# Sink attention in a fused decoder: biases as a third TensorE product, rotary products straight from PSUM

## The chip, the cores and the metric

The kernel runs on one Trainium2 chip, on all 8 cores. Each core takes 2 of the 16 sequences (128 tokens, 256 features) through the whole decoder, with no communication between cores. The metric is the device time of one execution in microseconds (us), taken from the slowest core. Engines are named as in the profile: PE is TensorE, PEld its weight loads, DVE is VectorE, ACT is ScalarE, POOL is GpSimd, SP is SyncE.

## The reference, cut to what matters

The decoder has twelve sublayers (four layers of attention, cross attention and feed-forward), each `x = x + f(layernorm(x))`. The change lies in the seventh, the attention of layer 2, with 32 query heads, 8 key heads of 64 features, and a sink logit for each head:

```python
q = jnp.einsum('bqm,muh->bquh', hidden_states, Wq) + bq      # 256 -> 2048
k = jnp.einsum('bkm,mvh->bkvh', hidden_states, Wk) + bk      # 256 -> 512
v = jnp.einsum('bkm,mvh->bkvh', hidden_states, Wv) + bv      # 256 -> 512
q = _interleaved_rope(q, cos, sin) * SCALE
k = _interleaved_rope(k, cos, sin) * SCALE
...
combined = jnp.concatenate([scores, sink_logits], axis=-1)
probs = jax.nn.softmax(combined.astype(jnp.float32), axis=-1)
attn = probs[..., :-1].astype(hidden_states.dtype)
out = jnp.einsum('buqk,bkuh->bquh', attn, v)
return jnp.einsum('bquh,uhm->bqm', out, Wo) + bo
```

## The kernel before, in words

The program is four blocks of three sublayers with a barrier of all engines between them (line 2961). Sink attention is the first sublayer of the third block, so each engine enters it from that barrier. Each engine runs its own list of instructions in order, and the lists meet in semaphores.

After the barrier PE runs 4 small products (`keep_clock`, line 192), DVE normalises the two sequences (line 267), PE transposes them (line 285), and ACT copies them out of PSUM (line 294). Then a loop of 20 steps, written out alike for every engine, staggers these jobs:

- Steps 0 to 11: one projection piece of 128 tokens x 512 features each, in the order k, v, q0, q1, q2, q3 for the first sequence and again for the second (I write k', v', q0' to q3' for these). PE makes a piece with two products (line 2123). Pieces 0 to 7 alternate between two PSUM banks, where piece n waits for piece n-2 to be read; pieces 8 to 11 all go through the bank `p_bank`, and from piece 9 on each waits for the one before it to be read.
- DVE adds the bias into the SBUF tile `raw` (line 2245, and line 2241 for v), which frees the bank (`piece_done`). For q and k it then makes the rotary products from `raw`: one with the cosines (line 2252) and two halves with the sines (lines 2255, 2257). POOL adds these up (line 2100), PE transposes the sum three steps later (line 2132), ACT copies it out (line 2198).
- Eight units of attention (0 to 3 for the first sequence, 4 to 7 for the second), at the steps in `SLOT`: 6, 7, 9, 10, 12, 13, 14, 15. PE makes the scores (line 2143); DVE takes the maxima (lines 2266, 2270), subtracts them (lines 2274, 2276), and so frees the score banks (`moved`); ACT takes exponentials (lines 2202, 2203); DVE sums and inverts (lines 2228, 2231, 2234), which in its list stands ahead of the next unit's maxima; POOL scales (line 2106); PE transposes the probabilities (line 2154, from step 9), multiplies with v (line 2165) and with the output weights (line 2175).
- ACT's `expert.round_select` (line 373) rounds a part of a later sublayer's weights. It stands ahead of the loop and waits for that sublayer's load.

DVE's list in the loop is what matters most: at step 6 k' and unit 0; at step 7 v', the sum of unit 0, unit 1; at step 8 q0'; at step 9 q1', the sum of unit 1, unit 2; at step 10 q2', the sum of unit 2, unit 3, and then the output bias (line 2282); at step 11 q3'; at step 12 the sum of unit 3, unit 4.

## Time and profile before

| | |
|---|---|
| median of 3 runs | 630.85 us (628.35 to 632.83) |
| the profiled execution | 629.97 us |
| its span, slowest core (core 0) | 628.2 us |
| spans of the 8 cores | 621.7 to 628.2 us |
| busy share of the span: PE, PEld, DVE, ACT, POOL | 86%, 71%, 63%, 52%, 41% |
| the stage's first projection product, core 0 | 422.00 us |

The span runs from the first to the last instruction of the slowest core; the profiled execution took 1.8 us more than it. "Busy" of PE is no sign of PE at its peak, since the ends of products are modelled. The shares are means over twelve unlike sublayers, so the change is read from its own stage, from about 420 to 512 us.

### The profile page before, as it was taken

What the parts mean: (1) busy time and instruction counts of PE and PEld (TensorE: products, weight loads), DVE (VectorE), ACT (ScalarE), POOL (GpSimd) and SP (SyncE); (2) the same over time, 40 slices, a digit from 0 to 9 for tenths busy, and PEclk for the clock granted to TensorE, in tenths of its full rate; (3) what the DMA queues carried; (4) which work ended last, traced back from release to release, by engine and by line L of the source; (5) the groups of instructions that cost most, each with busy time, mean ns of one, the idle gap of its engine ahead of it and who ended that gap; (6) DMA issues with size and microseconds to landing.
All of it is one profiled execution on the core that took longest, in us unless ns stands there. A gap on an engine that the chain in (4) does not pass through costs nothing. (4 is left out here: it accounts for less than half of the span.)

```text
span 628.2 us, 10514 instructions; the slowest of 8 cores (621.7 to 628.2 us)
## 1 busy us (share of the span) xinstructions
PE 541.4 (86%) x3680; PEld 447.6 (71%) x3680; DVE 395.5 (63%) x1043; ACT 326.5 (52%) x729; POOL 259.8 (41%) x233
## 2 busy tenths in 40 slices
PE   3999977898799789988969999869778888689997
PEld 2999974554699689984447888855445567469997
DVE  2578766899355356676876544237898845465554
ACT  4877733997664465533456664311233433336663
POOL 2556534011556254404695754203243311015884
PEclk9999997799899699999999998888779998579999
DMA  8970009200380660006000006605000039300000
GB/s 259 323 262 2 2 1 316 104 1 2 104 308 2 204 207 2 2 1 235 1 2 1 2 0 220 226 1 216 1 1 0 1 128 333 159 0 2 1 3 18
DMA packets 4084, 57.33 MB, mean 91 GB/s; under 512 B 576, under 2 KB 832, under 8 KB 1856
## 3 DMA queue, kind: packets, MB, share of 16 engines
q1 hardware_dynamic: 4032, 56.66, 26.5%
q8 instruction: 30, 0.49, 0.3%
q14 instruction: 22, 0.18, 0.1%
HBM read 56.40 MB, written 0.26 MB: 90 GB/s over the span
## 5 line engine op out<-in xcount | busy, mean ns | idle before, releaser
L390 POOL TENSOR_TENSOR exact_parts<-arena,exact_parts 128x768 fp32r<-128x768 f32 x36 | 66.5, 1849 | 31.0 <-PE bank L1205 23.7
L251 POOL TENSOR_TENSOR norm_sb<-norm_sb,half_sb 128x1 f32<-128x1 f32 x24 | 13.7, 580 | 92.5 <-DVE norm_sb L216 50.9
L383 ACT ACTIVATE exact_parts<-arena 128x768 fp32r<-128x768 f32 (+1 forms) x43 | 34.5, 823 | 30.3 <-PE bank L1205 24.9
L1170 PE MATMUL bank<-exact_parts 128*128 128x256 f32 x156 | 41.1, 285 | 0.0
L1171 PE MATMUL bank<-exact_parts 128*128 128x256 f32 x156 | 40.8, 283 | 0.0
L192 PE MATMUL bank<-const_sb 128*128 128x128 f32 x148 | 23.3, 320 | 15.5 <-PEq L2961 11.1
L1271 DVE TENSOR_TENSOR exact_parts<-bank,exact_parts 128x256 fp32r<-128x256 f32 x39 | 16.5, 424 | 30.9 <-ACT exact_parts L1231 30.8
L192 PEld LDWEIGHTS bank<-const_sb 128*128 128x128 f32 x148 | 22.9, 236 | 17.0 <-issue 11.8
L490 PE MATMUL bank<-exact_parts 128*128 128x256 f32 x96 | 26.6, 297 | 6.0 <-ACT exact_parts L589 6.0
L917 ACT ACTIVATE arena<-arena 128x256 f32<-128x256 f32 x64 | 29.0, 504 | 5.1 <-DVE arena L984 5.1
L1176 PE MATMUL bank<-exact_parts 128*128 128x256 f32 x156 | 31.4, 283 | 0.0
L2106 POOL TENSOR_TENSOR arena<-arena 128x1024 f32<-128x1024 f32 x8 | 15.2, 1900 | 36.1 <-DVE arena L2234 36.1
L1171 PEld LDWEIGHTS bank<-exact_parts 128*128 128x128 f32 x156 | 29.9, 192 | 0.0
L1170 PEld LDWEIGHTS bank<-exact_parts 128*128 128x128 f32 x156 | 29.9, 192 | 0.0
L456 POOL TENSOR_TENSOR exact_parts<-arena,exact_parts 128x512 fp32r<-128x512 f32 x16 | 23.4, 1466 | 11.2 <-ACT exact_parts L589 11.2
L1472 POOL TENSOR_TENSOR exact_parts<-arena,exact_parts 128x768 fp32r<-128x768 f32 x8 | 16.2, 2029 | 28.2 <-ACT exact_parts L1603 28.2
L2123 PE MATMUL bank<-arena,xn_features 128*128 128x512 f32 x48 | 27.1, 709 | 0.9 <-ACT xn_features L294 0.5
L849 PE MATMUL bank<-const_sb,arena 128*128 128x128 f32 x128 | 21.2, 296 | 6.6 <-ACT arena L910 5.5
L984 DVE CUSTOM_DVE_ANT_0 arena<-arena 128x256 f32<-128x256 f32 x64 | 26.7, 453 | 0.0
L491 PE MATMUL bank<-exact_parts 128*128 128x256 f32 x96 | 25.7, 288 | 0.0
L642 DVE TENSOR_TENSOR exact_parts<-arena,exact_parts 128x768 fp32r<-128x768 f32 x16 | 21.9, 1367 | 4.8 <-ACT exact_parts L589 4.8
L978 DVE TENSOR_TENSOR arena<-bank,arena 128x512 f32<-128x512 f32 x32 | 21.6, 678 | 4.7 <-PE bank L833 4.7
(404 smaller groups left out, 1845.1 us busy)
## 6 DMA issues: line engine op xcount, KB each, us to landing
arena<-in_w_L0a SPq DMA_DIRECT2D x7, 1280.0 KB, 22.5
arena<-in_w_L3late SPq DMA_DIRECT2D x1, 8064.0 KB, 27.7
arena<-in_w_L2a SPq DMA_DIRECT2D x1, 6800.0 KB, 24.8
arena<-in_w_L1a SPq DMA_DIRECT2D x1, 6280.0 KB, 23.0
arena<-in_w_L1x SPq DMA_DIRECT2D x1, 6272.0 KB, 22.6
arena<-in_w_L0f SPq DMA_DIRECT2D x1, 6088.0 KB, 23.4
arena<-in_w_L1f SPq DMA_DIRECT2D x1, 3608.0 KB, 13.8
arena<-in_w_L3f SPq DMA_DIRECT2D x1, 1552.0 KB, 14.1
```

What stands on the lines that cost most here:

```text
L192: core.nc.tensor.matmul(core.bank[1][:, D:D + P], core.ident, core.ident, start=True, stop=True)
L383: self.nc.scalar.activation(exact(self.high[:, i % self.slots, :]), self.chunk(i), ACT.Copy).then_inc(self.high_done, 1)
L390: on.tensor_tensor(exact(self.low[:, i % self.low_slots, :]), self.chunk(i), self.high[:, i % self.slots, :], ALU.subtract).then_inc(self. ...
L456: nc.gpsimd.tensor_tensor(low(r, part), pairs[:, r, lo:hi], wh[:, r % SLOTS, lo:hi], ALU.subtract).then_inc(wl_vo_done, 1)
L490: nc.tensor.matmul(bank, wide(high(h // 2, part))[:, i, k, :], xh[:, k, :], start=(k == 0), stop=False)
L491: nc.tensor.matmul(bank, wide(high(h // 2, part))[:, i, k, :], xl[:, k, :], start=False, stop=False)
L917: last = nc.scalar.activation(probs[:, u % SM, half * D:(half + 1) * D], sm[:, u % SM, half * D:(half + 1) * D], ACT.Exp, bias=peak_neg[:, ...
L984: last = nc.vector.tensor_tensor_reduce(out=part, in0=part, in1=fill[:, half * D:(half + 1) * D], scale=1.0, scalar=3e38, op0=ALU.add, op1 ...
L1170: nc.tensor.matmul(banks[n], high[:, n * KD + k, :], xh[:, k, :], start=(k == 0), stop=False)
L1171: nc.tensor.matmul(banks[n], high[:, n * KD + k, :], xl[:, k, :], start=False, stop=False)
L1176: last = nc.tensor.matmul(banks[n], low[:, n * KD + k, :], xh[:, k, :], start=False, stop=(k == KD - 1))
L2123: last = nc.tensor.matmul(piece_bank(n)[:, :], xcur[:, k, i * P:(i + 1) * P], rhs[:, k, :], start=(k == 0), stop=(k == KD - 1))
```

## The change: what it does

The biases move from DVE into the projection itself. Each bias row is split into a rounded high part and the rest: ACT writes the rounded row to 64 partitions (three instructions, for k, v and q, of 512, 512 and 2048 columns), ahead of everything else that it does in the stage, and DVE replaces the lower 32 of them by the difference to the exact row (three more, before its loop). A third product for each piece multiplies them with a tile of 1/32. With that the tile `raw` is gone, the rotary products read the PSUM bank, and ACT copies v out. A bank is now read when the last rotary product is done (`parts_done`) or v is copied (`v_done`), no longer when the bias add is. `round_select` moves into ACT's step 6.

```diff
+        def bank_read(n):
+            if KINDS[n % NK] == "v":
+                pe.wait_ge(v_done, n // NK + 1)
+            else:
+                pe.wait_ge(parts_done, ROPES.index(n) + 1)
         n_tensor(pe)
+        pe.wait_ge(rows_set, 1)
...
                 if n >= SLOT[LAG_T]:
-                    pe.wait_ge(piece_done, n)
+                    bank_read(n - 1)
                 elif n >= 2:
-                    pe.wait_ge(piece_done, n - 1)
+                    bank_read(n - 2)
                 for k in range(KD):
-                    last = nc.tensor.matmul(piece_bank(n)[:, :], xcur[:, k, i * P:(i + 1) * P], rhs[:, k, :],
-                                            start=(k == 0), stop=(k == KD - 1))
-                last.then_inc(piece_made, 1)
+                    nc.tensor.matmul(piece_bank(n)[:, :], xcur[:, k, i * P:(i + 1) * P], rhs[:, k, :], start=(k == 0), stop=False)
+                pe.wait_ge(bias_done, BIASES.index(kind[0]) + 1)
+                nc.tensor.matmul(piece_bank(n)[:, :], exact(all_rows[0:2 * ROWS, :]), exact(piece_bias(kind)),
+                                 start=False, stop=True).then_inc(piece_made, 1)
...
     @block.scalar
     def _(act):
+        act.wait_ge(core.weights_loaded["L2a"], 16)
+        act.wait_ge(core.sublayer_done, s["n"])
+        for kind in BIASES:
+            lo, hi = bias_at[kind]
+            nc.scalar.activation(exact(bias_rows[0:2 * ROWS, lo:hi]), w["b" + kind][0:2 * ROWS, :], ACT.Copy).then_inc(bias_high_done, 1)
         n_scalar(act)
-        expert.round_select(act)
         for step in range(STEPS):
+            if step < NP and KINDS[step % NK] == "v":
+                i = step // NK
+                act.wait_ge(piece_made, step + 1)
+                nc.scalar.copy(v[:, i, :], piece_bank(step)[:, :]).then_inc(v_done, 1)
+            if step == SLOT[0]:
+                expert.round_select(act)
...
     @block.vector
     def _(dve):
+        nc.vector.memset(all_rows[0:2 * ROWS, :], 1.0 / ROWS).then_inc(rows_set, 1)
         n_vector(dve)
         dve.wait_ge(core.weights_loaded["L2a"], 16)
+        for j, kind in enumerate(BIASES):
+            lo, hi = bias_at[kind]
+            low_rows = slice(ROWS, 2 * ROWS)
+            dve.wait_ge(bias_high_done, j + 1)
+            nc.vector.tensor_tensor(exact(bias_rows[low_rows, lo:hi]), w["b" + kind][low_rows, :], bias_rows[low_rows, lo:hi],
+                                    ALU.subtract).then_inc(bias_done, 1)
...
-                dve.wait_ge(piece_made, n + 1)
-                if kind == "v":
-                    nc.vector.tensor_tensor(v[:, i, :], piece_bank(n)[:, :], w["bv"], ALU.add).then_inc(piece_done, 1)
-                else:
+                if kind != "v":
                     r = ROPES.index(n)
-                    nc.vector.tensor_tensor(raw[:, r % 2, :], piece_bank(n)[:, :], bias, ALU.add).then_inc(piece_done, 1)
-                    dve.wait_ge(piece_done, n + 1)
+                    dve.wait_ge(piece_made, n + 1)
...
-                    nc.vector.tensor_tensor(cos_part[:, r % 2, :].rearrange("p (a d) -> p a d", a=16), halves,
+                    nc.vector.tensor_tensor(cos_part[:, r % 2, :].rearrange("p (a d) -> p a d", a=16),
+                                            piece_bank(n)[:, :].rearrange("p (a d) -> p a d", a=16),
                                             cos.to_broadcast([P, 16, 32]), ALU.mult)
-                    out, src = eights(sin_part[:, r % 2, :]), eights(raw[:, r % 2, :])
+                    out, src = eights(sin_part[:, r % 2, :]), eights(piece_bank(n)[:, :])
```

## Rows read from the trace of the kernel before

**Rows 1.** Busy times by stretch, core 0: PE, PEld, DVE, ACT, POOL, granted clock, DMA

```profile
422.00:432.00 10.00, 10.00 (x19) 4.42 (x20) 4.47 (x9) 0.63 (x1) 1.27 (x1) 0.72 0.73 278
432.00:442.50 10.50, 9.83 (x48) 5.33 (x46) 10.36 (x17) 3.04 (x4) 5.06 (x4) 1.00 0.15 61
442.50:452.00 9.50, 6.40 (x24) 3.80 (x24) 8.67 (x18) 1.93 (x5) 3.15 (x2) 0.64 0.00 0
```

**Rows 2.** Timeline, core 0, the start: start, duration, engine, line [idle before <- releaser]

```profile
419.97 0.68 PE L192 MATMUL bank<-const_sb 128*128 128x128 f32 x4 [3.68 <-PEq L2961]
...
421.06 0.89 ACT L294 ACTIVATE xn_features<-bank 128x256 f32<-128x256 f32 x2 [8.05 <-PE bank L285]
...
422.00 9.92 PE L2123 MATMUL bank<-arena,xn_features 128*128 128x512 f32 x16 [0.47 <-ACT xn_features L294]
...
425.89 0.69 DVE L2245 TENSOR_TENSOR arena<-bank,arena 128x512 f32<-128x512 f32 x1 [5.02 <-PE bank L2123]
...
438.32 1.16 PE L2143 MATMUL bank<-arena 64*128 64x128 f32 x16
```

**Rows 3.** Timeline, core 0: DVE's rotary pieces beside POOL and without it

```profile
437.39 0.68 DVE L2245 TENSOR_TENSOR arena<-bank,arena 128x512 f32<-128x512 f32 x1
437.54 1.26 POOL L2100 TENSOR_TENSOR arena<-arena 128x512 f32<-128x512 f32 x1 [1.30 <-DVE arena L2257]
...
438.10 1.26 DVE L2252 TENSOR_TENSOR arena<-arena,const_sb 128x512 f32<-128x512 f32 x1
...
439.95 0.68 DVE L2245 TENSOR_TENSOR arena<-bank,arena 128x512 f32<-128x512 f32 x1
...
454.34 0.69 DVE L2245 TENSOR_TENSOR arena<-bank,arena 128x512 f32<-128x512 f32 x1 [0.68 <-PE bank L2123]
...
455.06 0.69 DVE L2252 TENSOR_TENSOR arena<-arena,const_sb 128x512 f32<-128x512 f32 x1
...
456.34 1.21 DVE L2228 TENSOR_REDUCE arena<-arena 128x8 f32<-128x1024 f32 x1
```

**Rows 4.** Timeline, core 0: ACT rounding a row of 512 columns, and one of 2816

```profile
430.56 0.63 ACT L373 ACTIVATE exact_parts<-arena 128x512 fp32r<-128x512 f32 x1 [8.61 <-DMA arena<-in_w_L2f]
...
554.31 2.55 ACT L373 ACTIVATE exact_parts<-arena 128x2816 fp32r<-128x2816 f32 x1 [2.89 <-DVE x_tokens L2617]
```

**Rows 5.** Timeline of PE, core 0, another sublayer: rounded products of 512 columns at half clock

```profile
105.27 0.63 PE L777 MATMUL bank<-exact_parts 128*128 128x512 f32 x1
105.70 0.63 PE L778 MATMUL bank<-exact_parts 128*128 128x512 f32 x1
```

**Rows 6.** Timeline, core 0, from unit 0 to unit 4

```profile
442.51 1.27 DVE L2266 TENSOR_REDUCE arena<-bank 128x4 f32<-128x512 f32 x2
...
445.54 2.08 PE L2143 MATMUL bank<-arena 64*128 64x128 f32 x16 [3.70 <-DVE arena L2276]
...
446.61 1.22 DVE L2228 TENSOR_REDUCE arena<-arena 128x8 f32<-128x1024 f32 x1 [0.62 <-ACT arena L2203]
...
451.58 0.68 DVE L2245 TENSOR_TENSOR arena<-bank,arena 128x512 f32<-128x512 f32 x1
...
452.31 1.98 PE L2123 MATMUL bank<-arena,xn_features 128*128 128x512 f32 x4 [0.38 <-DVE arena L2245]
...
457.91 1.24 DVE L2266 TENSOR_REDUCE arena<-bank 128x4 f32<-128x512 f32 x2
...
462.55 2.08 PE L2143 MATMUL bank<-arena 64*128 64x128 f32 x16 [3.98 <-DVE arena L2276]
...
470.49 0.69 DVE L2245 TENSOR_TENSOR arena<-bank,arena 128x512 f32<-128x512 f32 x1 [0.53 <-PE bank L2123]
...
471.21 1.64 DVE L2252 TENSOR_TENSOR arena<-arena,const_sb 128x512 f32<-128x512 f32 x1
...
475.01 1.24 DVE L2266 TENSOR_REDUCE arena<-bank 128x4 f32<-128x512 f32 x2
```

**Rows 7.** Timeline of core 2: the scores of unit 3, after PE's idle time

```profile
463.23 1.16 PE L2143 MATMUL bank<-arena 64*128 64x128 f32 x16 [3.98 <-DVE arena L2276]
```

More of the change, by code:

```diff
@@ L2062, in sink_attention @@
     xcur = core.xnT.rearrange("p k b t -> p k (b t)")
-    raw, cos_part, sin_part, turned_in = (carve(2, 512) for _ in range(4))
+    cos_part, sin_part, turned_in = (carve(2, 512) for _ in range(3))
     qT, kT, v = carve(2, 16, P), carve(2, 4, P), carve(2, 512)
@@ L2151, in _ @@
                     pe.wait_ge(pT_done, u)
+                else:
+                    bank_read(SLOT[LAG_T] - 2)
                 for e in range(2):
```

13 lines of the change are left out of this document (9 added, 4 removed).

## The prediction, made before the changed kernel ran

> **What bounds the kernel now.** The page's busy shares are means over twelve sublayers, so I went to the table of busy time by stretch first, cut at this stage's own joints, then to the timeline there. Three stretches show a bound that moves [rows 1]. From 422 to 432 PE has work all the time and DVE is busy 4.47 of 10 us: PE sets the pace, at a mean clock of 0.72. From 432 to 442.5 DVE is busy 10.36 of 10.5 us: DVE sets it, though PE too is busy 9.83. From 442.5 to 452 DVE has 8.67 of 9.5 us, while PE falls to 6.40 at clock 0.64. From unit 4 on (475 us) no projection is left, and nothing that the change touches; all terms below are shifts of the start of unit 4's maxima, 475.01 before [rows 6]. What moves it moves the end of the stage, and the end of the program, one for one: the sublayers follow each other through x.
>
> The sum is made against the profiled execution of 629.97 us (span 628.2 and 1.8 around it). That is 0.9 us under the median of 630.85; I put the shift on the median.
>
> **The start, which gets later.** After the barrier PE begins at 419.97, and ACT's first job waits until 421.06 [rows 2]. In the change ACT has first to round 512, 512 and 2048 columns. Rounding took 0.63 us for 512 columns and 2.55 us for 2816 [rows 4]: 0.83 ns per column and 0.2 fixed, so 1.9 us for 2048. That the rows are of 128 partitions and these of 64 I take as no saving. 0.6 + 0.6 + 1.9, less some overlap of one with the next, is 2.9 us; ACT leaves at about 422.9, not 421.06, and the first product starts 1.85 us late, at 423.85 (before: 422.00). Bounds: nothing, if ACT could start before the others (it cannot: the barrier), and 2.1 us with no overlap. DVE's three remainders come to 0.69 + 0.69 + 4 x 0.61, near 3.8 us by the price of a two-input row of 512 [rows 3]; they are through at about 425.3, while DVE waited until 425.89 anyway and now waits longer, so they cost nothing. Without that cover they would be 3.8 us of DVE. The fill of 64x128 delays the normalisation by 0.1 us, under ACT's 2.9.
>
> The third product of a piece: rounded products of 512 columns follow each other at 0.43 us at half clock [rows 5], so 0.21 at full. Bounds: 0.21 to 0.43 at full clock, if the change of kind costs something; I take 0.21, since the row is of just this form. Before, PE ran without a gap worth naming from 422.00 to the scores of unit 0, which ended at 438.32 + 1.16 = 439.48 [rows 2]; DVE came to them only at 442.51 [rows 6], 3.0 us later. Seven pieces lie in between: 7 x 0.21 and 0.2 more for the one at half clock, 1.7 us. So the new end of these scores is 439.48 + 1.85 + 1.7 = 443.0. DVE is no longer the bound here: a rotary piece took 2.56 us beside POOL (437.39 to 439.95) and 2.00 alone, 454.34 to 456.34 [rows 3], and without its bias add it takes 455.06 to 456.34, 1.28 us, against some 1.9 us for PE to make one (1.98 for the four records of a piece [rows 6], less the modelled tail of the last, and 0.21). Hence **unit 0 begins at 443.0, 0.5 us later than before**. The whole gain of DVE up to there (six adds of 0.7, one v, four stalls of 0.57) is used up by PE, which takes over as the bound.
>
> The stall: line 2252, SBUF on both inputs, took 1.26 us with POOL's add running and 0.69 without it [rows 3]. Line 2245, which reads PSUM, shows no such form. I take it that the new products, which read PSUM, never stall.
>
> The price of reading PSUM: the add from PSUM took 0.68 us and the product from SBUF 0.69, both of 128x512 [rows 3], so nothing. The Trainium skill, "VectorE: DVE Perf Modes", section "The TRN2 errata — SBUF-src ops pay a fixed extra latency per instruction", speaks against the change: its table gives a VectorE instruction with a PSUM source 62 cycles more than one with an SBUF source. By that table each rotary piece would take about 0.2 us longer, and with the five pieces of DVE's chain below the sum would be near 1 us higher. The rows show no such difference.
>
> **From unit 0 to unit 4.** Here I walk along DVE's list, in times of core 0.
> - Unit 0's exponentials set the sum of unit 0 (446.61, after an idle 0.62 [rows 6]): with v' gone from DVE this idle only grows. The v' add saves nothing. Shift +0.5: 447.1.
> - The sum and unit 1 take 446.61 to 451.58 [rows 6], so q0' starts at 452.1.
> - **The new wait.** Piece 9 (q1') waits for piece 8 to be read. Before, that was the add: 451.58 to PE's start at 452.31, 0.73 us [rows 6]. Now it is all three products, 1.4 us: PE starts at 453.5. Queued behind this wait on PE are the k' transposes, unit 2's scores and unit 0's probabilities; DVE stands idle for q1', since nothing of its list may pass it.
> - PE itself had been idle 3.70 us before 445.54 [rows 6] and ran at half clock after that. Now it comes to that wait at about 445.3 (443.0, v' 1.9, transposes 0.4) and is let go at 446.05, so that gap shrinks to 0.7. It then does unit 1's scores, piece 8 and the q3 transposes at full clock until 449.7, and waits 3.8 us for q0'. Gaps of 3.70 and 3.98 were both followed by scores of 2.08 us, half clock, on core 0 [rows 6]; the other cores are alike (seven such rows) but for core 2, which had the same 3.98 and kept 1.16 [rows 7]. So I take the clock as fallen. From PE's start to DVE's read a piece took 454.34 - 452.31 = 2.03 us at full clock [rows 3, 6] and 425.89 - 422.00 = 3.89 at half [rows 2]; with the third product 2.24 and 4.32. q1' is read at 457.8 (before: 454.34), and done at 459.1 (before: 456.34).
> - Sum of unit 1: 456.34 to 457.91, 1.57 us [rows 3, 6]; unit 2 begins at 460.7. Unit 2 takes 457.91 to 462.55 less 0.2 for PE's answer, 4.42: 465.1. q2' 1.28: 466.4. The sum of unit 2 and unit 3 take 4.96 as those of units 0 and 1 did: 471.4. The output bias 0.7: 472.1. q3' is there already, as PE is at full clock again by 460.3 even if this spell of half clock is as long as the last, which was at most 6.8 us (clock 0.64 over 9.5 us is half clock for 72% of it [rows 1]); 1.28: 473.4.
> - Before, q3' was late: DVE waited 0.53 for it and then stalled (1.64 instead of 0.69), from 470.49 to 473.44 [rows 6]. This is where the delay is given back.
> - Sum of unit 3, 1.57: unit 4 at 474.9. Its scores come by another way, the exponentials of unit 3, the copy and transposes of q0' and q1' and the scores themselves, 471.6 + 1.1 + 0.6 + 0.5 + 1.2: 475.1.
>
> Forecast: **+0.1 us**, no change: 631.0. ACT's v copies, 0.6 us each, and the moved `round_select`, 0.63 us, lie in idle time (ACT is busy 3.04 of 10.5 us [rows 1]); without that cover 1.8 us. POOL's list is as it was, and no DMA is moved.
>
> **Rivals.**
> - *The clock holds* before piece 9, as on core 2. q1' is done at 457.05, unit 3 at 469.3; then the clock falls where it did before (462.55, as PE has a gap of 3.4), and q3' comes at 463.25 + 7.94 + 0.3 = 471.5: 472.8 and unit 4 at 474.4. That is -0.6: 630.2. For it: rows 7. Against: seven of eight cores fell after 3.70.
> - *The clock rises late at the start* (the slower side). The mean clock of 0.72 over ten us [rows 1] is half clock for 5.6 of them, from 422.00 to 427.6, PE having run 4 warm products and the transposes just before, with 0.47 us idle in between [rows 2]. Now 2.35 us are idle there. If that costs the rise as much again, 5.6 us more at half clock, unit 0 comes 2.8 us later, and all behind it: +2.9, 633.8. It decides if the rise comes later than 429.5, as PE's scores then are what DVE waits for. The Trainium skill, "TensorE: Matmul & The Clock Gate", section "HAM oscillation — how this bites in real kernels", states that pauses between groups of products bring the throttle back and each group then starts at half rate; by that this and the fall before piece 9 would both be paid. For the other direction: a rise at the old 427.6 us would give back 0.9.
> - *DVE bounds everything*: its work shrinks by ten adds of 0.7 and two of 0.7, four stalls of 0.57 and one of 0.95, 11.6 us, and if all were on the path it would be 619.3. Against: DVE's wait of 5.02 at the start, PE's 9.83 of 10.5 us.
> - *The products still stall beside POOL*: then the change doesn't free DVE of that. Hidden up to unit 0, at q3' 0.6 us: 631.6.
>
> **How the numbers follow.** Forecast 0.45 (631.0), clock holds 0.25 (630.2), late rise 0.17 (633.8), still stalling 0.05 (631.6), DVE bounds all 0.03 (619.3), other 0.05. The cost of the third product (7 x 0.21 more at its upper bound, +1.5) and of ACT's start lie within. With the scatter of medians of three runs, 628.35 to 632.83 before, the range is 628.2 to 633.9. A measurement of this kernel can tell about 1%, 6.3 us, from no change; only "DVE bounds all", or an unforeseen stall on the other side, lies beyond it: faster 0.03, same 0.94, slower 0.03.
>
> **What would show it.** In the changed profile: the first projection product 1.7 to 2.1 us later after the barrier; DVE waiting for PE before every rotary piece up to k'; the first product 9 starting over 1.3 us after q0' is begun, and DVE idle some 2 to 4 us before q1'; cosine products of 0.7 us everywhere; unit 0 to unit 4 in 32.1 us (before 32.5). Wrong would make me: a unit 0 earlier than before relative to the barrier (55.0 us from 419.97 to 475.01), which means that ACT's prologue or the third product is cheaper than its rows; a piece 9 that doesn't wait; or units 5 to 7 changing their pace.

## The result, and the profile after

The changed kernel took 633.97 us in the median, the kernel before 631.22 us beside it, 20 executions each: a ratio of 1.0044 [1.0024, 1.0063]. It is slower by 0.44%, some 2.8 us, where 631.0 and no change were forecast, with a range up to 633.9. A later comparison of the same two gave 1.0029 [1.001, 1.0048].

In some executions the cores of one die run at a lower granted clock than the others; the ratios leave these out, and since the profiled execution of the changed kernel was one of them, its rows are read on core 5 of the other die (span 626.0 us).

The stage is compared by when it reaches its joints, counted from PE's first product after the barrier, in the median of the eight cores of one profiled execution each:

| us after PE's first product | before | changed | shift |
|---|---|---|---|
| first projection product | 2.51 | 3.64 | +1.13 |
| maxima of unit 0 | 22.31 | 24.43 | +2.12 |
| unit 1 | 27.98 | 30.12 | +2.14 |
| unit 2 | 37.70 | 41.99 | +4.29 |
| unit 3 | 45.68 | 49.17 | +3.49 |
| unit 4 | 54.47 | 57.79 | +3.32 |
| unit 7 | 74.32 | 77.27 | +2.95 |
| the next barrier's first product | 119.0 | 122.9 | +3.9 |

Core 0 of the kernel before, whose rows stand ahead of the prediction, reached unit 4 at 55.04; the other cores spread from 52.8 to 54.8. The stages ahead of this one, which the change doesn't touch, took 417.0 us up to PE's first product before and 419.3 in the changed kernel (medians of the cores); over the fourteen profiled executions this start lies between 417.0 and 421.4, so the joints say more of a kernel than the length of one whole profiled execution.

The timeline of the changed kernel, core 5, from the barrier to the first pieces (start, duration, engine, line, and in brackets the idle time ahead and what ended it) answers to [rows 2]:

```profile
416.22 0.68 PE L192 MATMUL bank<-const_sb 128*128 128x128 f32 x4 [3.68 <-PEq L2991]
416.28 2.95 ACT L2204 ACTIVATE exact_parts<-arena 64x512 fp32r<-64x512 f32 x3 [7.03 <-PEq L2991]
...
419.14 0.63 ACT L294 ACTIVATE xn_features<-bank 128x256 f32<-128x256 f32 x2
419.87 3.75 PE L2138 MATMUL bank<-arena,xn_features 128*128 128x512 f32 x4 [2.08 <-issue]
...
426.36 1.98 PE L2138 MATMUL bank<-arena,xn_features 128*128 128x512 f32 x4
428.27 0.50 PE L2140 MATMUL bank<-exact_parts 64*128 64x512 f32 x1
428.70 1.98 PE L2138 MATMUL bank<-arena,xn_features 128*128 128x512 f32 x4
428.81 0.69 DVE L2281 TENSOR_TENSOR arena<-bank,const_sb 128x512 f32<-128x512 f32 x1 [3.26 <-PE bank L2140]
...
439.43 1.16 PE L2159 MATMUL bank<-arena 64*128 64x128 f32 x16
...
440.64 1.29 DVE L2296 TENSOR_REDUCE arena<-bank 128x4 f32<-128x512 f32 x2 [0.33 <-PE bank L2159]
```

ACT's three roundings take 2.95 us and hold up the copies of L294. DVE now waits for PE ahead of rotary pieces (3.26 us at 428.81). The number that matters most is the distance of one piece from the next: 428.70 - 426.36 = 2.34 us at full clock, with a row of 1.98 for the two products as before. And unit 0's maxima come behind PE's scores at once, after 0.33 us; before, DVE came to them 3.0 us late [rows 2, 6]. The busy times by stretch (PE, PEld, DVE, ACT, POOL, granted clock, DMA share, GB/s) answer to [rows 1]:

```profile
419.90:429.90 10.00, 10.00 (x18) 3.73 (x19) 4.27 (x8) 0.59 (x1) 1.26 (x1) 0.81 0.76 307
429.90:440.60 10.70, 10.70 (x47) 5.02 (x45) 5.68 (x13) 2.75 (x5) 4.75 (x4) 1.00 0.00 1
```

In the second stretch PE is full and DVE fell from 10.36 to 5.68 us: the bound has changed engine, and PE has more to do than DVE had. The mean clock of the first is 0.81, not 0.72: half clock for 3.8 us after the first product, where it was 5.6 on core 0 of the kernel before (2.5 to 5.2 on its other cores, 2.9 to 4.9 on all cores of the changed kernel).

The same timeline from unit 1 to unit 4, again a selection of its rows, answers to [rows 6]:

```profile
449.73 0.68 DVE L2281 TENSOR_TENSOR arena<-bank,const_sb 128x512 f32<-128x512 f32 x1
451.13 3.58 PE L2138 MATMUL bank<-arena,xn_features 128*128 128x512 f32 x4 [3.37 <-DVE arena L2287]
455.18 0.69 DVE L2281 TENSOR_TENSOR arena<-bank,const_sb 128x512 f32<-128x512 f32 x1 [4.11 <-PE bank L2140]
...
465.31 1.24 DVE L2296 TENSOR_REDUCE arena<-bank 128x4 f32<-128x512 f32 x2
...
468.92 1.60 POOL L2107 TENSOR_TENSOR arena<-arena 128x512 f32<-128x512 f32 x1 [1.55 <-PE bank L2148]
468.94 1.04 ACT L2231 ACTIVATE arena<-arena 128x1024 f32<-128x1024 f32 x1
469.31 0.69 DVE L2281 TENSOR_TENSOR arena<-bank,const_sb 128x512 f32<-128x512 f32 x1
469.89 0.57 ACT L2235 COPY arena<-bank 128x512 f32<-128x512 f32 x1
470.36 0.59 ACT L2226 COPY arena<-bank 128x512 f32<-128x512 f32 x1
471.09 0.76 PE L2148 MATMUL bank<-const_sb,arena 128*128 128x128 f32 x4 [2.31 <-ACT arena L2226]
471.78 2.08 PE L2159 MATMUL bank<-arena 64*128 64x128 f32 x16
473.90 1.29 DVE L2296 TENSOR_REDUCE arena<-bank 128x4 f32<-128x512 f32 x2 [1.68 <-PE bank L2159]
```

PE starts piece 9 (451.13) 1.40 us after DVE begins q0' (449.73), at half clock after 3.37 us without work, and DVE stands idle for 4.11 us. The cosine product takes 0.69 us, beside POOL's 1.60 too (469.31). Unit 4 comes 8.6 us after unit 3 and not 7.1: ahead of it stands a chain over ACT, with a copy (L2235) between the exponentials and the copy of q0' (L2226), then the transposes, then scores of 2.08 us at half clock.

### The profile page after: what moved, and what is told of

It reads as the page before. It is cut to its first block and busy times, and to the rows that moved or that the text cites. A ratio compares the mean times of both kernels' runs of the same rounds, so it can differ in the third digit from the quotient of the medians.

```text
span 641.1 us, 10536 instructions; the slowest of 8 cores (624.4 to 641.1 us)
## 1 busy us (share of the span) xinstructions
PE 561.0 (88%) x3692; PEld 460.4 (72%) x3692; DVE 387.4 (60%) x1035; ACT 330.9 (52%) x734; POOL 259.7 (41%) x233
## 5 line engine op out<-in xcount | busy, mean ns | idle before, releaser
L1170 PE MATMUL bank<-exact_parts 128*128 128x256 f32 x156 | 42.1, 291 | 0.0
L1171 PE MATMUL bank<-exact_parts 128*128 128x256 f32 x156 | 41.8, 289 | 0.0
L192 PEld LDWEIGHTS bank<-const_sb 128*128 128x128 f32 x148 | 22.4, 232 | 16.6 <-issue 11.8
L1176 PE MATMUL bank<-exact_parts 128*128 128x256 f32 x156 | 32.2, 289 | 0.0
L490 PE MATMUL bank<-exact_parts 128*128 128x256 f32 x96 | 26.7, 298 | 6.1 <-ACT exact_parts L589 6.1
L2138 PE MATMUL bank<-arena,xn_features 128*128 128x512 f32 x48 | 26.9, 689 | 5.7 <-DVE arena L2287 3.4
L1171 PEld LDWEIGHTS bank<-exact_parts 128*128 128x128 f32 x156 | 31.1, 200 | 0.0
L1170 PEld LDWEIGHTS bank<-exact_parts 128*128 128x128 f32 x156 | 31.1, 199 | 0.0
L1863 PE MATMUL bank<-arena,xn_features 128*128 128x512 f32 x48 | 26.7, 696 | 0.8 <-ACT xn_features L294 0.8
L491 PE MATMUL bank<-exact_parts 128*128 128x256 f32 x96 | 25.7, 288 | 0.0
L1176 PEld LDWEIGHTS bank<-exact_parts 128*128 128x128 f32 x156 | 25.2, 200 | 0.0
```

The lines of the kernel that those rows point to most:

```text
L192: core.nc.tensor.matmul(core.bank[1][:, D:D + P], core.ident, core.ident, start=True, stop=True)
L490: nc.tensor.matmul(bank, wide(high(h // 2, part))[:, i, k, :], xh[:, k, :], start=(k == 0), stop=False)
L491: nc.tensor.matmul(bank, wide(high(h // 2, part))[:, i, k, :], xl[:, k, :], start=False, stop=False)
L1170: nc.tensor.matmul(banks[n], high[:, n * KD + k, :], xh[:, k, :], start=(k == 0), stop=False)
L1171: nc.tensor.matmul(banks[n], high[:, n * KD + k, :], xl[:, k, :], start=False, stop=False)
L1176: last = nc.tensor.matmul(banks[n], low[:, n * KD + k, :], xh[:, k, :], start=False, stop=(k == KD - 1))
```

## The experiments

Unless said otherwise each edit is made to the changed kernel. The table gives the joints as above, in us after PE's first product, in the median of eight cores of one profiled execution, and the ratio to the kernel before, timed beside each on the same chip.

| kernel | first product | unit 0 | unit 2 | unit 3 | unit 4 | unit 7 | ratio to before |
|---|---|---|---|---|---|---|---|
| before | 2.51 | 22.31 | 37.70 | 45.68 | 54.47 | 74.32 | |
| changed | 3.64 | 24.43 | 41.99 | 49.17 | 57.79 | 77.27 | 1.0044 |
| e1_round_after | 2.15 | 23.39 | 40.54 | 47.83 | 55.38 | 74.91 | 1.0039 [1.0019, 1.0058] |
| e2_two_banks | 3.65 | 24.33 | 37.51 | 44.81 | 52.93 | 72.78 | 1.0033 [1.0002, 1.0063] |
| e3_no_third | 3.65 | 20.20 | 36.88 | 44.17 | 51.72 | 71.02 | 0.998 [0.9964, 0.9997] |
| e6_before_late_bank | 2.25 | 22.29 | 39.70 | 47.68 | 55.77 | 75.72 | 1.004 [1.0013, 1.0067] |
| e5_third_first | 4.34 | 24.25 | 42.11 | 49.41 | 58.29 | 77.25 | 1.005 [1.0012, 1.0088] |
| e14_third_twice | 3.64 | 25.91 | 43.07 | 50.14 | 57.70 | 77.05 | (one execution) |
| e7_copy_early | 3.65 | 24.38 | 41.69 | 48.98 | 55.81 | 75.66 | 1.0006 [0.9969, 1.0043] |
| e4_all | 2.27 | 23.43 | 36.97 | 44.04 | 50.86 | 70.73 | 0.9944 [0.9918, 0.997] |
| e11_in_place_copy_early | 2.14 | 20.53 | 35.16 | 43.13 | 50.79 | 70.69 | 0.9956 [0.9929, 0.9983] |
| e15_mixed | 2.25 | 21.14 | 34.30 | 41.60 | 48.43 | 68.28 | 0.9919 [0.9888, 0.9951] |

**e3_no_third: the third product left out**, and with it the biases of q, k and v, which this kernel's result lacks. The roundings stay.

```diff
                 for k in range(KD):
-                    nc.tensor.matmul(piece_bank(n)[:, :], xcur[:, k, i * P:(i + 1) * P], rhs[:, k, :], start=(k == 0), stop=False)
-                pe.wait_ge(bias_done, BIASES.index(kind[0]) + 1)
-                nc.tensor.matmul(piece_bank(n)[:, :], exact(all_rows[0:2 * ROWS, :]), exact(piece_bias(kind)),
-                                 start=False, stop=True).then_inc(piece_made, 1)
+                    last = nc.tensor.matmul(piece_bank(n)[:, :], xcur[:, k, i * P:(i + 1) * P], rhs[:, k, :], start=(k == 0), stop=(k == KD - 1))
+                last.then_inc(piece_made, 1)
```

> The changed kernel without the third product of each piece, so the biases of q, k and v are left out of the result; their rows are still rounded. In the changed kernel the first projection product to unit 0's maxima takes about 20.5 us, and a piece at full clock starts 2.34 us after the one before it (before: 1.72). Theory A (a third product costs 0.62 us, three times what I took): pieces 1.72 apart, unit 0 about 4.3 us earlier, and the execution 4 us or more faster than the changed kernel, so faster than the kernel before by 1 us or more. Rival B (0.21 us each as I predicted, and the rest is another wait): 1.5 us earlier.

Unit 0 came 4.23 us earlier. Over seven pieces that is 0.60 us each, near three times the 0.21 of the forecast. In the timeline of its core 1 two pieces without a third product follow each other at full clock:

```profile
428.32 3.60 PE L2138 MATMUL bank<-arena,xn_features 128*128 128x512 f32 x8
```

Two pieces last 3.60 us and one alone 1.88 (the row at 449.70 of e2, below), so they are 1.72 apart. With the third product the distance was 2.34: 0.62 more. Its time came out 0.2% under the kernel before, where the changed kernel lies 0.44% above it: some 4 us, as theory A had it.

**e14_third_twice: the same product made twice in a row, each with half the factor**, so that the sum is the same.

```diff
-                nc.tensor.matmul(piece_bank(n)[:, :], exact(all_rows[0:2 * ROWS, :]), exact(piece_bias(kind)),
-                                 start=False, stop=True).then_inc(piece_made, 1)
+                for again in range(2):
+                    last = nc.tensor.matmul(piece_bank(n)[:, :], exact(all_rows[0:2 * ROWS, :]), exact(piece_bias(kind)),
+                                            start=False, stop=(again == 1))
+                last.then_inc(piece_made, 1)
...
-        nc.vector.memset(all_rows[0:2 * ROWS, :], 1.0 / ROWS)
+        nc.vector.memset(all_rows[0:2 * ROWS, :], 0.5 / ROWS)
```

> The changed kernel with the third product of each piece made twice in a row, each with half the factor, so that one of the two has no change of kind on one side. The result is the same. Theory A (0.21 us for the product and about 0.2 at each of the two changes of kind): the second one adds 0.21 us, and pieces at full clock lie 2.56 us apart. Rival B (a product of this kind, of 64 rows and 512 columns, costs 0.6 us by itself): 2.97 apart, and unit 0 2.9 us or more later.

Unit 0 came 1.48 us later than in the changed kernel, 7 x 0.21. The timeline of PE, core 0:

```profile
425.41 0.73 PE L2141 MATMUL bank<-exact_parts 64*128 64x512 f32 x2
...
427.99 0.73 PE L2141 MATMUL bank<-exact_parts 64*128 64x512 f32 x2
```

A piece takes 2.58 us (427.99 - 425.41) against 2.34. The second product in a row costs 0.21 to 0.24, as [rows 5] gave it; the first costs 0.62. Some 0.4 us of a piece is therefore not the product itself, but comes with going from the projection's products to it and back. The two differ in kind (plain f32, rounded), as theory A has it, but also in rows: the projection multiplies over 128 rows (`128*128`), the bias product over 64 (`64*128`). This run can't tell one from the other.

**e5_third_first: the rounded product ahead of the two others**, to see whether the third one waits for the sum before it in the same bank.

```diff
+                nc.tensor.matmul(piece_bank(n)[:, :], exact(all_rows[0:2 * ROWS, :]), exact(piece_bias(kind)), start=True, stop=False)
                 for k in range(KD):
-                    nc.tensor.matmul(piece_bank(n)[:, :], xcur[:, k, i * P:(i + 1) * P], rhs[:, k, :], start=(k == 0), stop=False)
-                nc.tensor.matmul(piece_bank(n)[:, :], exact(all_rows[0:2 * ROWS, :]), exact(piece_bias(kind)),
-                                 start=False, stop=True).then_inc(piece_made, 1)
+                    last = nc.tensor.matmul(piece_bank(n)[:, :], xcur[:, k, i * P:(i + 1) * P], rhs[:, k, :], start=False, stop=(k == KD - 1))
+                last.then_inc(piece_made, 1)
```

> The changed kernel with the product of the bias rows ahead of the two products of the projection, not behind them. In the changed kernel a piece at full clock takes 2.34 us on PE, of which 0.43 lie between the start of the third product and the next piece, and 1.91 between the start of the piece and that of the third product (four records of 0.43 would be 1.72). Theory A (0.2 us are lost at each change from one kind of product to the other, besides 0.21 for the product): the order is no matter, pieces stay 2.34 us apart and unit 0 at 24.4 us after the barrier. Rival B (what is lost is the wait for the sum of the products before it in the same bank): unit 0 comes 1.4 us earlier.

Nothing was saved on a piece, so the sum in the bank isn't what is waited for (the first plain product now stands behind a rounded one, hence 4.34): on core 1 one third product (line 2138 here) starts 2.35 us after the other.

```profile
431.71 0.50 PE L2138 MATMUL bank<-exact_parts 64*128 64x512 f32 x1
432.14 1.98 PE L2141 MATMUL bank<-arena,xn_features 128*128 128x512 f32 x4
434.06 0.50 PE L2138 MATMUL bank<-exact_parts 64*128 64x512 f32 x1
```

From the rounded product's start to the next plain one's are 0.43 us instead of 0.21, and the plain ones occupy 1.92 and not 1.72. In either order the bias product is entered and left once a piece.

**Kind or rows?** The kernel before holds both changes separately. The timeline of PE, core 0, around the scores of unit 0, all of it plain f32: transposes over 128 rows, scores over 64, projection and transposes over 128.

```profile
437.79 0.60 PE L2132 MATMUL bank<-const_sb,arena 128*128 128x128 f32 x4
438.32 1.16 PE L2143 MATMUL bank<-arena 64*128 64x128 f32 x16
439.41 1.98 PE L2123 MATMUL bank<-arena,xn_features 128*128 128x512 f32 x4
441.23 0.60 PE L2132 MATMUL bank<-const_sb,arena 128*128 128x128 f32 x4
```

Figures of 0.1 us and less are from the single records that these rows put together. The four transposes take 0.53 us up to the scores, where four follow each other in 0.44: 0.09 more. The scores run in eight pairs, one pair each 0.11 us, 0.89 together, and take 1.09: 0.20 more, 0.10 behind the first pair and 0.10 behind the last. The piece behind them takes 1.82 and not 1.72: 0.10 more. That is 0.4 us for going to 64 rows and back, with no change of kind. The third product's 0.4 us lie in the same places: 0.52 instead of 0.43 ahead of it (the last record of the plain products), 0.43 instead of 0.21 for itself, 0.53 instead of 0.43 behind it (the first record of the next).

The other way round, in another sublayer, plain products give way to rounded ones of 256 columns, and neither has 64 rows or fewer (core 0):

```profile
407.64 0.60 PE L2367 MATMUL bank<-arena 72*128 72x256 f32 x2
408.08 0.59 PE L2368 MATMUL bank<-arena 72*128 72x256 f32 x2
408.32 0.47 PE L2350 MATMUL bank<-exact_parts 128*128 128x256 f32 x1
408.63 0.28 PE L2351 MATMUL bank<-exact_parts 128*128 128x256 f32 x1
408.75 0.28 PE L2350 MATMUL bank<-exact_parts 128*128 128x256 f32 x1
```

Two plain records take 0.44 (408.08 - 407.64) and a rounded product 0.12 (408.75 - 408.63). From 408.08 to 408.63 are 0.55 us, their sum: the change of kind costs nothing. (The row at 408.32 begins early, 0.03 us behind the last plain record ahead of it, so its own distance to the next, 0.31, is no cost.) So the traces put the 0.4 us down to the change between 128 and 64 rows, and not to the change of kind. No kernel ran with the biases spread over 128 rows, which would test it.

**e1_round_after: ACT's three roundings behind its work on the features.**

```diff
-        for kind in BIASES:
-            lo, hi = bias_at[kind]
-            nc.scalar.activation(exact(bias_rows[0:2 * ROWS, lo:hi]), w["b" + kind][0:2 * ROWS, :], ACT.Copy).then_inc(bias_high_done, 1)
         n_scalar(act)
+        for kind in BIASES:
+            lo, hi = bias_at[kind]
+            nc.scalar.activation(exact(bias_rows[0:2 * ROWS, lo:hi]), w["b" + kind][0:2 * ROWS, :], ACT.Copy).then_inc(bias_high_done, 1)
```

> The changed kernel, but ACT copies the two normalised sequences out of PSUM first and rounds the three bias rows after them. Measured from PE's first instruction after the barrier, in the changed kernel the first projection product starts at 3.64 us (before: 2.03 to 2.52) and unit 0's maxima at 24.0 to 24.9 (before: 21.5 to 22.5). Theory A (ACT's prologue is on the path, and costs its 1.3 us or so one for one): product at 2.1 to 2.6, unit 0 at about 23.0, and the execution 1.2 to 1.6 us faster than the changed kernel. Rival B (the start is lost to the clock: the longer idle time of PE ahead of its first product delays the rise to full clock, and the prologue itself is little): the mean granted clock of the ten us after the first product is higher than in the changed kernel, and unit 0 comes 2 us or more earlier. Rival C (the third product sets unit 0, as it waits for the bias rows): unit 0 doesn't move, since the rows of q are then ready only 4.5 us after the barrier's end.

The first product came 1.49 us earlier and unit 0 1.04 us. On core 0:

```profile
418.46 2.94 ACT L2205 ACTIVATE exact_parts<-arena 64x512 fp32r<-64x512 f32 x3
418.66 3.75 PE L2138 MATMUL bank<-arena,xn_features 128*128 128x512 f32 x4 [0.52 <-issue]
```

The roundings (2.94 us) now run beside the first piece. Of 1.49 us only 1.04 arrives, in two ways. On four cores the half clock lasts 4.0 to 5.5 us from the first product, so that an earlier first piece runs more of its time at it. On the other four it lasts 1.6 to 2.1 us, and there DVE is what PE waits for: it is at the difference rows of q (2.28 us) until 426.04, begins the k piece only then, and frees the bank for q0 late. From the timeline of core 2:

```profile
427.70 1.98 PE L2138 MATMUL bank<-arena,xn_features 128*128 128x512 f32 x4 [1.13 <-DVE arena L2287]
```

This kernel reached the next barrier after 119.6 us, 3.3 ahead of the changed kernel, yet its ratio was 1.0039 beside 1.0044. The late rise of the clock described under e17 shows on two of its eight cores only, as in the changed kernel, so it doesn't explain this, and where the gain went in the timed executions stays open.

**e2_two_banks and e6_before_late_bank: the late bank, taken away and put in alone.** e2 lets pieces 8 to 11 alternate between `p_bank` and `y_bank`, so that piece n waits for n-2 again:

```diff
-    piece_bank = lambda n: t_bank[1] if n % 2 == 1 and n < SLOT[LAG_T] else p_bank
+    piece_bank = lambda n: p_bank if n % 2 == 0 else (t_bank[1] if n < SLOT[LAG_T] else y_bank)
...
-                if n >= SLOT[LAG_T]:
-                    bank_read(n - 1)
-                elif n >= 2:
+                if n >= 2:
                     bank_read(n - 2)
...
                 pe.wait_ge(oT_done, u + 1)
+                if u == 0:
+                    bank_read(NP - 1)
```

> The changed kernel, but pieces 8 to 11 alternate between two banks (the second is that of the output product, which is first written at step 12 and then waits until piece 11 is read), so piece 9 no longer waits for piece 8's three rotary products. In the changed kernel unit 1's maxima to unit 2's take 11.7 to 12.4 us (before: 9.72). Theory A (the late release of the one bank, with the fall of the clock behind it, costs this): they take about 9.0 us, as q1' is made while DVE works on unit 1, and the execution is 2 to 3 us faster. Rival B (the delay comes with the third product, whichever bank it writes): it stays above 11.

e6 is the kernel before, where piece 9 and on wait for the rotary products of the piece ahead, and not for its bias add:

```diff
                 if n >= SLOT[LAG_T]:
-                    pe.wait_ge(piece_done, n)
+                    pe.wait_ge(parts_done, ROPES.index(n - 1) + 1)
```

> The kernel before with one wait changed: pieces 9 to 11 wait until the piece before them has gone through its rotary products, no longer only through its bias add. Everything else is as before. Theory A (a late release of the bank is a cost of its own): PE starts piece 9 about 2.1 us after DVE starts on piece 8, not 0.73; unit 1 to unit 2 takes 11.1 us at full clock and up to 13 if the clock falls in the longer gap (before: 9.72), and the execution is 1.4 us slower or more. Rival B (it only matters together with the third product): no difference.

From unit 1 to unit 2 took 9.72 us before, 11.87 in the changed kernel, 7.49 in e2 (theory A had said 9.0) and 11.74 in e6. The late bank alone makes this step long, and it makes it so in the kernel before too: e6 took 0.4% longer than that kernel. The timeline of e2, core 0, has the products of piece 9 under way ahead of the read of piece 8, and DVE's cosine products of q0' and q1' 1.26 us apart:

```profile
449.70 1.88 PE L2136 MATMUL bank<-arena,xn_features 128*128 128x512 f32 x4
...
451.83 0.68 DVE L2281 TENSOR_TENSOR arena<-bank,const_sb 128x512 f32<-128x512 f32 x1
453.09 0.69 DVE L2281 TENSOR_TENSOR arena<-bank,const_sb 128x512 f32<-128x512 f32 x1
```

In that of e6, core 0, PE starts when DVE's third rotary product is done (L2257), after 3.03 us without work, at half clock, and DVE is idle for 3.47 us:

```profile
448.36 3.38 PE L2123 MATMUL bank<-arena,xn_features 128*128 128x512 f32 x4 [3.03 <-DVE arena L2257]
451.78 0.69 DVE L2245 TENSOR_TENSOR arena<-bank,arena 128x512 f32<-128x512 f32 x1 [3.47 <-PE bank L2123]
```

e2 reached unit 7 4.5 us ahead of the changed kernel, but its time gained hardly 1 us of that. e17 below takes this up.

**e7_copy_early: ACT copies q0' out before the exponentials of unit 3**, at step 10 and no longer at step 11.

```diff
-            if step - LAG_X in ROPES:
-                n = step - LAG_X
+            for n in ([step - LAG_X, step + 1 - LAG_X] if step == SLOT[3] else [step - LAG_X] if step != SLOT[3] + 1 else []):
+                if n not in ROPES:
+                    continue
```

> The changed kernel with one instruction of ACT moved: the copy of the turned q0' (step 11) stands ahead of unit 3's exponentials. In the changed kernel unit 3's maxima to unit 4's take 8.6 us (before: 8.8), since after unit 3 is freed there follow one after another its exponentials, the copy of unit 0's output, the copy of q0', the transposes of q1' and unit 4's scores, and DVE waits 1.7 us for these. Theory A (this chain binds): 7.3 us, the scores at full clock, DVE bound by unit 3's exponentials and sum, and the execution 1 us or more faster. Rival B (DVE's own list or piece 11 binds): no change.

Unit 3 to unit 4 fell from 8.62 to 6.83 us, in the medians; on two of the eight cores it took 8.3 and 9.5, and on the second of these (core 3) PE was still at half clock ahead of piece 11, and DVE waited 1.54 us for it. The interval of the ratio, [0.9969, 1.0043], overlaps that of the changed kernel, [1.0024, 1.0063], so the gain in time is likely and not certain. The timeline, core 0: the copy ends ahead of the exponentials, and the scores run at full clock, 1.16 us.

```profile
473.61 0.58 ACT L2227 COPY arena<-bank 128x512 f32<-128x512 f32 x1 [1.78 <-PE bank L2148]
474.20 1.05 ACT L2232 ACTIVATE arena<-arena 128x1024 f32<-128x1024 f32 x1
474.89 1.16 PE L2159 MATMUL bank<-arena 64*128 64x128 f32 x16
```

**e4_all: e1, e2 and e7 together.**

> The changed kernel with three repairs at once: ACT rounds the bias rows behind the normalised copies, pieces 8 to 11 use two banks, and q0' is copied ahead of unit 3's exponentials. By the costs seen singly (unit 0 1.0 us earlier, unit 1 to 2 4.4 us shorter, unit 3 to 4 1.4 us shorter) unit 7's maxima come at 70.4 us after the barrier (changed kernel: 77.3, kernel before: 74.3), and the execution is 3 to 4 us faster than the kernel before. If instead the costs replace each other (one wait takes the place of the other), 73 or later and no faster than before.

All three gains stand: unit 7 at 70.73, 3.6 us ahead of the kernel before, and 627.51 us against 631.48.

**e11_in_place_copy_early: the kernel before, with its bias add on DVE written back into the PSUM bank**, rotary products read from there, the banks of e2 and the copy of e7; no third product.

```diff
-                    nc.vector.tensor_tensor(raw[:, r % 2, :], piece_bank(n)[:, :], bias, ALU.add).then_inc(piece_done, 1)
+                    nc.vector.tensor_tensor(piece_bank(n)[:, :], piece_bank(n)[:, :], bias, ALU.add).then_inc(piece_done, 1)
```

> The kernel before, without the third product: DVE adds the bias in place in the PSUM bank, and the rotary products read that bank; pieces 8 to 11 use two banks, and q0' is copied ahead of unit 3's exponentials. This asks whether the rotary products' reading PSUM, which ends the stalls beside POOL, was worth having by itself. Theory A: a rotary piece costs DVE 2.0 us always (before: 2.56 beside POOL), unit 0 comes 2.3 us earlier than before (20.0 us after the barrier), units 1 to 2 take 9.1 us or less, 3 to 4 7.3, unit 7 at 70 us or less, and the execution 3 to 4 us faster than before. Rival B (an add that writes PSUM and products that wait for it are slower than from SBUF): a piece takes over 2.3 us and unit 0 doesn't move.

On core 1 a whole piece, the add included, takes 436.74 - 434.58 = 2.16 us beside POOL's add, where it took 2.56 [rows 3]; the cosine product starts while POOL runs and takes 0.69 us.

```profile
434.58 0.69 DVE L2255 TENSOR_TENSOR bank<-bank,arena 128x512 f32<-128x512 f32 x1
435.12 1.27 POOL L2100 TENSOR_TENSOR arena<-arena 128x512 f32<-128x512 f32 x1 [1.27 <-PE bank L2137]
435.31 0.69 DVE L2262 TENSOR_TENSOR arena<-bank,const_sb 128x512 f32<-128x512 f32 x1
...
436.74 0.70 DVE L2255 TENSOR_TENSOR bank<-bank,arena 128x512 f32<-128x512 f32 x1
```

Unit 0 came 1.8 us ahead of the kernel before, where neither the banks nor the copy play a part yet: DVE is relieved of the stall alone, and PE has no third product to make. The time, 628.96 us against 631.48, is that of all three edits together.

**e15_mixed: e4, but the first sequence's six pieces with the add of e11, the second's with the third product.** In the changed kernel PE bounds the first sequence's pieces and DVE has more to do behind them, so each gets the form that spares it.

```diff
+                if n >= NK:
+                    pe.wait_ge(bias_done, BIASES.index(kind[0]) + 1)
+                    last = nc.tensor.matmul(piece_bank(n)[:, :], exact(all_rows[0:2 * ROWS, :]), exact(piece_bias(kind)),
+                                            start=False, stop=True)
...
+                    if n < NK:
+                        nc.vector.tensor_tensor(piece_bank(n)[:, :], piece_bank(n)[:, :], bias, ALU.add).then_inc(piece_done, 1)
+                        dve.wait_ge(piece_done, r + 1)
```

> A version built from what the others showed: the pieces of the first sequence, where PE sets the pace, get their biases from DVE, in place in the PSUM bank (no third product); k', v' and the q' pieces, where DVE sets it, get them by the third product. The bias rows are rounded behind the normalised copies, the last four pieces use two banks, and q0' is copied ahead of unit 3's exponentials. From the start to unit 0 it should go as the version with the biases added in place (20.5 us after the barrier, perhaps 0.6 more for the rounding of q's rows on DVE), and from there to unit 7 as the version with all repairs (47.3 us): unit 7 at about 68.3, and 5 to 6 us faster than the kernel before, ratio 0.991. If the costs replace each other: 70.7 as either of the two, ratio 0.995.

The fastest of all: 626.89 us against 632.09, 0.9919 [0.9888, 0.9951], and faster than both kernels.

**e16_changed_again and e17_two_banks_again: where does e2's gain go?** The changed kernel and e2, both as they were, once more beside each other.

> The changed kernel itself once more, on the same chip as the next run, so that the two can be compared there. Ratio to the kernel before 1.0044 as measured before.

> The changed kernel with two banks for pieces 8 to 11, run again, since its first timing (ratio 1.0033 to the kernel before) and its trace didn't agree: there unit 7's maxima came 1.5 us earlier after the barrier than in the kernel before, and the last of the four blocks took 90.2 us on five cores, where six cores of the kernel before took 86.7. Theory A (that is chance: in each execution a core's clock rises late or early in the last block): now the ratio is below 1.001, and at least 2 us faster than the changed kernel beside it. Rival B (it belongs to this kernel, by the time at which its last block begins): 1.003 again, and the last block at 90 us again.

Unit 7 at 77.10 and 72.67, the next barrier's first product at 122.9 in the changed kernel and 117.1 in e17, yet 632.44 and 630.52 us (1.0029 [1.001, 1.0048] and 1.0014 [0.9985, 1.0043]). So 5.8 us at that barrier are 1.9 at the end, near theory A's 2 us, but the ratio isn't under 1.001, and the block is long again as in rival B. The last block, after it, took 86.9 us in the changed kernel and 90.2 in e17 (six of eight cores; in e2 seven). Busy times of its first 16 us, core 1 (columns as above), of the kernel before:

```profile
535.90:543.90 8.00, 6.15 (x28) 4.80 (x29) 4.61 (x10) 4.41 (x10) 0.00 (x0) 0.57 0.16 54
543.90:551.90 8.00, 6.52 (x34) 4.82 (x33) 4.68 (x21) 4.72 (x9) 1.22 (x2) 1.00 0.00 0
```

and of e17:

```profile
535.60:543.60 8.00, 6.37 (x27) 4.85 (x27) 4.32 (x8) 4.41 (x10) 0.00 (x0) 0.50 0.38 138
543.60:551.60 8.00, 7.80 (x21) 5.52 (x21) 2.90 (x15) 2.07 (x8) 0.00 (x0) 0.50 0.00 0
```

The same instructions run at full clock from some 7 us into the block, or only from some 16 us (0.57 and then 1.00, or 0.50 twice). The late rise costs about 3.5 us. In the profiled executions it takes that much of the 5.8 us on six cores. It doesn't belong to one kernel or to an early arrival as such: three of eight cores of the kernel before take 90 us too, two of the changed kernel, five of e3, four each of e6, e11, e14 and e15, and none of e4, which reached unit 7 two us ahead of e2. What it goes with, over the 112 cores of the fourteen profiled executions, is when the granted clock fell around that barrier's first product. On all 41 cores where it had fallen 0.5 to 1.6 us before, it rose 15.4 to 16.6 us behind that product, and the block took 89.8 to 91.8 us. On the 71 others, where it fell at most 0.46 us before or up to 0.8 us behind, it rose after 6.4 to 7.6 us, and the block took 86.4 to 87.0 us on 69 of them (89.9 on two). Which of the two a kernel meets follows from all that PE did before, and can't be read from its gain in this stage; no kernel shifted that barrier alone.

## Why the prediction was wrong, step by step

**The step that failed is the cost of the third product**, "0.21 to 0.43 at full clock, if the change of kind costs something; I take 0.21, since the row is of just this form". It is 0.62 us a piece (e3, e14), above even the upper bound. The row was not of this form: it has rounded products of 128 rows, each behind another of 128 (`128*128`), and the third product has 64 rows and stands alone between plain ones of 128. Going to 64 rows and back costs some 0.4 us, which the scores of the kernel before show without any change of kind; the change of kind, which the prediction named as the risk, costs nothing at 408 us. I priced the instruction and not its neighbours. Seven pieces of 0.41 more make 2.9 us at unit 0.

**A term the other way** was priced only in a rival: "a rise at the old 427.6 us would give back 0.9". On core 5 it did: half clock lasted 3.8 us from the first product, and not the 5.6 of core 0 before. And the first product came 1.6 us later than core 0's, not 1.85, though ACT's prologue took 2.95 us as worked out (2.9). 2.9 - 0.9 - 0.25, less the 0.2 that I had put on for half clock, is 1.55; unit 0 was forecast at 23.0 after PE's first product and came at 24.4, 1.4 later.

**The *late rise* rival** did not come as priced: in the changed kernel the clock rose 6.5 to 8.5 us after PE's first product, before 5.0 to 7.7, and not 5.6 us later. But the longer pause isn't harmless, as all the traces together show. Where PE stood idle for 0.47 or 0.52 us ahead of the first projection product (before, e1, e4, e6, e11, e15), the clock rose as early as 3.6 to 4.1 us after PE's first product on 17 of 48 cores. Where it stood idle for 1.6 to 2.4 us (the changed kernel and all others), it did so on none of 64, 6.5 us being the earliest. In the one profiled execution of the kernel before no core had the early rise, so the table above doesn't show this loss.

**Unit 0 to unit 1**, no change: right, 5.67 and 5.69 us. *The new wait* of piece 9: right in mechanism and size, 12.0 us forecast from unit 1 to unit 2, 11.87 measured, with the fallen clock and 4.1 us of idle DVE; e2 and e6 show it as the cause. *The clock holds* fell. The Trainium skill, "TensorE: Matmul & The Clock Gate", section "HAM oscillation — how this bites in real kernels", states that each group of products begins at half rate after a pause. Here the trace agrees at piece 9: 3.37 us without work, then 3.58 us for the products of a piece instead of 1.98. Unit 2 to unit 3, 7.3 forecast: right, 7.18.

**The second failed step is the way to unit 4**: "the exponentials of unit 3, the copy and transposes of q0' and q1' and the scores themselves, 471.6 + 1.1 + 0.6 + 0.5 + 1.2: 475.1" (the figures add up to 475.0). Unit 3 to unit 4 took 8.62 us, forecast 7.1. The chain was the right one, and nothing hid it any more. But it holds one more copy on ACT, that of unit 0's output (0.57 us, of which 0.47 shows, 470.36 - 469.89), which the kernel before has too and which my walk left out. And PE, left 2.31 us without work by it, made the scores at half clock, 2.08 us and not 1.16. The forecast sentence "This is where the delay is given back" was true of q3', which was there when DVE came to it; but nothing was gained by that, since DVE then waited 1.68 us for the scores. e7 took the copy of q0' out of the chain, and the step came down to 6.83.

**What held:** a cosine product from PSUM takes 0.67 to 0.69 us on all 80 occasions in the changed kernel, beside POOL too, so the *still stalling* rival fell, as did *DVE bounds everything* (DVE busy 5.68 of 10.7 us). The v' add saved nothing. The Trainium skill, "VectorE: DVE Perf Modes", section "The TRN2 errata — SBUF-src ops pay a fixed extra latency per instruction", gives PSUM sources a higher fixed cost than SBUF sources; the measurement decides against it here, 0.69 us from PSUM and 0.69 from SBUF [rows 3]. The cover that I named for `round_select` and the v copies held up to unit 3: `round_select` (0.63 us at 437.30, core 5) ends 1.6 us before ACT's next job, and the steps between the joints keep their forecast length.

**The sum.** Forecast at unit 4 +0.1; by core 0's own row [rows 6] and the changed median it is +2.75, by medians +3.3. Of the 2.65 between forecast and measurement 1.4 came by unit 0 and 1.5 between units 3 and 4, less 0.25 in the steps between them. The time moved by 2.8. That this is so near to 2.75 is in part luck, as more was lost behind unit 4: from unit 7 to the last add to x of the attention the changed kernel took 18.4 us against 17.1, since the clock fell for 3.4 us (PE's output products at 500.30 took 2.90 us and not 1.99, core 5), which I had not foreseen, and the next barrier came 3.9 us later. Where that surplus went isn't shown: the joints are of one profiled execution each, the times medians of 20. The forecast also said that a loss of this size could hardly be told from none, but 20 executions told it.

## What to carry to other kernels

Price an instruction in the company that it will have: look for a row where it follows its new neighbour, not only one where it repeats, and compare the rows of both products as well as their type. When work is taken off an engine in each of many equal steps, work out the step of the engine that takes over first, and the wait that a buffer's later release brings; here neither engine's form was best everywhere, and giving each stretch the form that spares its own bound, together with the later roundings, the two banks and the early copy, won 0.8% (e15; those three in the changed kernel, e4, won 0.6%). And walk the whole chain behind a given-back delay, with every copy in it and the clock after the pause that it makes.

## What the runs showed of the hardware that was not expected

- A rounded product of 64 rows and 512 columns costs 0.21 to 0.24 us behind another of its form and 0.62 alone between plain products of 128 rows (e3, e5, e14). The scores of the kernel before show the same 0.4 us for going from 128 rows to 64 and back among plain products; a change of kind alone, at 408 us, shows no cost.
- A bias add in place in PSUM takes 0.69 us, and none of the 80 cosine products behind it (8 cores) took longer than that (e11). The stall of 1.26 us beside POOL [rows 3] was seen only where both inputs were in SBUF.
- With 1.6 to 2.4 us without work ahead of the first projection product the clock never rose before 6.5 us after PE's first product (64 cores); with 0.47 or 0.52 us it rose at 3.6 to 4.1 us on 17 of 48.
- The same last block takes about 86.5 or 90 us on a core, as the clock rises some 7 or 16 us into it. All 41 cores on which the clock had fallen 0.5 us or more ahead of the barrier's first product took 90, and 69 of the 71 others 86.5.
